# Modulation columns at the head of an adaLN block: which engine makes which scale column, and in what order its chunks are loaded

## The edit

GpSimd makes the scale column of chunk 0, and VectorE those of chunks 1, 2 and 3. TensorE takes chunk 0's scale column up between the second and the third transposed tile. Chunks 1 and 2 of wmod are issued ahead of q's weights. GpSimd, and no longer ScalarE, makes the high part of q's weights of head 0. VectorE's order of work is rearranged, the last block of the first gate row moves behind q's and k's low parts, and the warm-up has 44 matmuls instead of 48.

```diff
-WARM_UP = 48
+WARM_UP = 44
-DVE_COLS = (2, 3)
-POOL_COL = 1
+DVE_COLS = (1, 2, 3)
...
             for k in range(KT):
                 sp.dma_start(cols_in[:, k, :, :, :], wmod_cols[k, :, :, :, :]).then_inc(d_cols[k], 16)
-                if k == 0:
+                if k == 2:
                     load_w0(0)
...
-            pool.wait_ge(d_cols[POOL_COL], 16)
+            pool.wait_ge(d_cols[0], 16)
             pool.wait_ge(s_cs, 1)
-            pool.tensor_tensor(part.rearrange("p (j m) -> p j m", j=KT), cols_in[:, POOL_COL, :, SCALE1, :],
+            pool.tensor_tensor(part.rearrange("p (j m) -> p j m", j=KT), cols_in[:, 0, :, SCALE1, :],
...
-            split_wqk(0, [0])
-            pool.wait_ge(d_w0[1], 16)
-            pool.tensor_copy(w_hl[:, 0, HI, D:2 * D], wqkv_raw[:, 0, 1, :, :].rearrange("p k n -> p (k n)")).then_inc(s_wkhi0, 1)
-            pool.wait_ge(s_wkhi0, 1)
-            split_part(0, 1).then_inc(s_wqklo, 1)
+            for a in range(2):
+                pool.wait_ge(d_w0[a], 16)
+                pool.tensor_copy(w_hl[:, 0, HI, a * D:(a + 1) * D],
+                                 wqkv_raw[:, 0, a, :, :].rearrange("p k n -> p (k n)")).then_inc(s_w0hi, 1)
+                pool.wait_ge(s_w0hi, a + 1)
+                split_part(0, a).then_inc(s_wqklo, 1)
...
-            w0_hi(0)
             for k in range(KT):
                 act.wait_ge(s_xT, k + 1)
...
             mod1_cols(0)
-            col_part(2)
-            mod1_cols(1)
+            col_part(1)
+            col_part(2, lambda: mod1_cols(1))
             h_lo_first(0)
-            col_part(3, lambda: mod1_cols(2))
+            mod1_cols(2)
+            col_part(3)
+            h_lo_first(1)
             mod1_cols(3)
-            for k in range(1, KT):
+            for k in range(2, KT):
                 h_lo_first(k)
-            row_part(ROW_GA)
+            row_part(ROW_GA, range(KT - 1))
             q_lo(0)
             k_lo(0)
+            row_part(ROW_GA, [KT - 1])
...
-                steps = [(k, (w, HI)) for k in his for w in (LO, HI)] + [(k, (HI, LO)) for k in los]
+                steps = [(k, (w, HI)) for k in his for w in (HI, LO)] + [(k, (HI, LO)) for k in los]
...
             modulation_col(0, SHIFT)
-            modulation_col(0, SCALE1)
             for t in range(ST):
+                if t == 2:
+                    modulation_col(0, SCALE1)
                 if t < ST - 1:
                     pe.wait_ge(s_xn, t + 1)
...
             project_first_q([0], [0], True, False)
+            project_first_q([1], [], False, False)
             modulation_col(3, SCALE1)
-            project_first_q([1], [], False, False)
 
             first_k = (lambda p: w_hl[:, 0, p, D:D + DH]), (lambda p: hT_hl[:, p, 0, :])
-            pe.wait_ge(s_wkhi0, 1)
+            pe.wait_ge(s_w0hi, 2)
```

More of the change, by code:

```diff
@@ L163, in adaln_block @@
         s_const, s_ones, s_cs = sem("s_const"), sem("s_ones"), sem("s_cs")
-        s_colpart, s_colpool, s_cols, s_mod1 = sem("s_colpart"), sem("s_colpool"), sem("s_cols"), sem("s_mod1")
+        s_colpart, s_cols, s_mod1 = sem("s_colpart"), sem("s_cols"), sem("s_mod1")
         s_part, s_parthi, s_partlo, s_row, s_guard, s_rowdone = (sem("s_part"), sem("s_parthi"), sem("s_partlo"),
@@ L170, in adaln_block @@
         s_wqkhi, s_wqklo, s_wvhi, s_wvlo = sem("s_wqkhi"), sem("s_wqklo"), sem("s_wvhi"), sem("s_wvlo")
-        s_wkhi0 = sem("s_wkhi0")
+        s_w0hi, s_colpool = sem("s_w0hi"), sem("s_colpool")
         s_wogate, s_wohi, s_wolo = sem("s_wogate"), sem("s_wohi"), sem("s_wolo")
@@ L375, in split_wqk @@
                 for a in parts:
-                    pool.wait_ge(s_wqkhi, 2 * h + 1)
+                    pool.wait_ge(s_wqkhi, 2 * h - 1)
                     split_part(h, a).then_inc(s_wqklo, 1)
@@ L453, in _, with wv_hi0 @@
             act.activation(ones_r[:, :], ident[:, :], ACT.Copy, scale=0.0, bias=1.0).then_inc(s_ones, 1)
[L455 to L458, removed]
+            def wv_hi0():
+                act.wait_ge(d_w0[2], 16)
+                act.activation(w_hl[:, 0, HI, 2 * D:3 * D], wqkv_raw[:, 0, 2, :, :].rearrange("p k n -> p (k n)"),
+                               ACT.Copy).then_inc(s_wvhi, 1)
             def wqk_hi(h):
@@ L587, in _ @@
                 act.activation(hT_hl[:, HI, k, :], ps[k][:, :], ACT.Copy).then_inc(s_hhi, 1)
-            w0_hi(2)
+            wv_hi0()
             q_hi(0)
@@ L1129, in modulation_col @@
                     pe.wait_ge(s_mod1, k - 1)
-                if (k, a) == (POOL_COL, SCALE1):
+                if (k, a) == (0, SCALE1):
                     pe.wait_ge(s_colpool, 3)
```

## What the kernel has to compute

```python
mod = (silu(c) @ wmod).reshape(B, 6, 1, -1)
sa, ca, ga, sb, cb, gb = (mod[:, i] for i in range(6))
h = layernorm(x) * (1 + ca) + sa                 # x: 8 x 512 x 512
x = x + floor(ga) * attention(h, w_qkv, w_o)     # 16 heads of 128
h = layernorm(x) * (1 + cb) + sb
x = x + floor(gb) * ffn(h)                       # 1408 hidden, int weights and scales
```

## Where the time went without the edit

| what | before |
|---|---|
| median of 3 runs | 315.33 us (314.23 to 317.21) |
| profiled execution, its own time | 317.34 us |
| its span, slowest core (core 3) | 315.5 us |
| spans of the other seven cores | 310.5 to 311.2 us |
| PE busy, slowest core | 306.3 us, 97% of the span |
| DVE, ACT, POOL busy | 223.0, 185.0, 130.4 us |
| warm-up matmuls, core 3 | 48 in 7.54 us |
| one scale column on POOL (L408, L412) | 1.04 + 1.25 us |
| one scale column on DVE (L835, L840) | 0.35 + 0.75 + 0.35 us |
| high part of one 128x512 weight tile on POOL (L416) | 0.61 us |
| low part of one 128x512 weight tile on POOL (L370) | 1.26 us |

### One profiled run, no edit

One profiled execution on the slowest core, in us unless ns is written; L12 is line 12 of the kernel. 1 busy time (PEld: TensorE's weight loads), 2 busy tenths in 40 slices (PEclk: granted clock), 3 DMA queues, 4 the chain that ended last, 5 costly groups with the idle time before them and its releaser, 6 DMA issues.

```text
span 315.5 us, 4243 instructions; the slowest of 8 cores (310.5 to 315.5 us)
## 1 busy us (share of the span) xinstructions
PE 306.3 (97%) x1454; PEld 257.6 (82%) x1454; DVE 223.0 (71%) x389; ACT 185.0 (59%) x352; POOL 130.4 (41%) x115
## 2 busy tenths in 40 slices
PE   7889999999999999999999999999999999999993
PEld 7787888888888888888887888888887999888882
DVE  2547888887888868886788967667877958333334
ACT  3336676678666765858496675956682437253210
POOL 1153564698664645454545655462710210000002
PEclk9959999999999999999999999999999999999998
DMA  7981691274551953376133541400310009400003
GB/s 186 292 317 39 192 309 35 66 238 119 211 199 33 334 162 100 97 277 185 47 135 101 198 146 45 145 0 3 148 51 0 2 0 358 143 0 2 1 2 135
DMA packets 12695, 39.90 MB, mean 126 GB/s; under 512 B 1792, under 2 KB 2048, under 8 KB 12160
## 3 DMA queue, kind: packets, MB, share of 16 engines
q1 hardware_dynamic: 12240, 39.21, 37.8%
q10 hardware_dynamic: 432, 0.40, 0.4%
HBM read 38.55 MB, written 1.05 MB: 125 GB/s over the span
## 4 chain that ended last, share of the span: by engine, by line
PE 92%; DMA 3%; POOL 1%; issue 1%; SPq 1%; POOLq 0%; DVE 0%
PE bank L1006 86%; DMA w_int<-wmod_cols 3%; PE bank L1022 2%; PE bank L1139 1%; PE bank L1084 1%; PE bank L1148 1%; SPq L298 1%; PE bank L1116 0%; POOL res L443 0%; POOL silu L412 0%; POOL silu L408 0%; PE bank L1087 0%; PE bank L1112 0%; PE bank L1135 0%; POOLq L78 0%
## 5 line engine op out<-in xcount | busy, mean ns | idle before, releaser
L1006 PE MATMUL bank<-hT_hl,w_hl 128*128 128x512 f32 (+1 forms) x676 | 153.3, 383 | 0.0
L1006 PEld LDWEIGHTS bank<-hT_hl,w_hl 128*128 128x128 f32 x676 | 123.5, 188 | 24.8 <-issue 0.4
L370 POOL TENSOR_TENSOR w_hl<-wqkv_raw,w_hl 128x512 fp32r<-128x512 f32 x48 | 61.7, 1300 | 35.7 <-ACT w_hl L464 30.0
L1006 PE MATMUL bank<-wo_hl,v_hl 128*128 128x512 f32 x208 | 50.0, 391 | 0.0
L495 ACT ACTIVATE bank<-bank,neg_max 128x512 f32<-128x512 f32 x62 | 40.7, 656 | 12.4 <-DVE neg_max L709 12.4
L1006 PE MATMUL bank<-k_hl,q_hl 128*128 128x512 f32 x192 | 46.2, 390 | 0.0
L1006 PEld LDWEIGHTS bank<-wo_hl,v_hl 128*128 128x128 f32 x208 | 38.9, 188 | 8.1
L709 DVE TENSOR_REDUCE neg_max<-bank 128x1 f32<-128x512 f32 x64 | 42.0, 688 | 1.3 <-PE bank L1006 1.2
L1006 PEld LDWEIGHTS bank<-k_hl,q_hl 128*128 128x128 f32 x192 | 36.0, 188 | 7.5
L391 POOL TENSOR_TENSOR wo_hl<-wo_raw,wo_hl 128x512 fp32r<-128x512 f32 x16 | 20.6, 1295 | 30.2 <-ACT wo_hl L478 30.2
L396 POOL TENSOR_TENSOR v_hl<-v_sum,v_hl 128x512 fp32r<-128x512 f32 x15 | 19.4, 1296 | 25.5 <-ACT v_hl L525 25.3
(11 more groups left out here) (140 smaller groups left out, 393.4 us busy)
## 6 DMA issues: line engine op xcount, KB each, us to landing
w_int<-wffn SPq DMA_DIRECT2D x15, 768.0 KB, 5.6
wqkv_raw<-wqkv SPq DMA_DIRECT2D x15, 512.0 KB, 4.3
wqkv_raw<-wqkv SPq DMA_DIRECT2D x18, 256.0 KB, 3.6
wo_raw<-wo SPq DMA_DIRECT2D x16, 256.0 KB, 3.1
hF<-wmod_rows SPq DMA_DIRECT2D x3, 1024.0 KB, 6.0
wqkv_raw<-wffn SPq DMA_DIRECT2D x3, 768.0 KB, 4.9
w_int<-wmod_cols SPq DMA_DIRECT2D x4, 512.0 KB, 11.3
res<-x SPq DMA_DIRECT2D x4, 256.0 KB, 4.4
```

The lines of the kernel that those rows point to most:

```text
L370: return pool.tensor_tensor(w_hl[:, h % 2, LO, cols], wqkv_raw[:, h % 2, a, :, :].rearrange("p k n -> p (k n)"), as_f32(w_hl[:, h % 2, HI, ...
L1006: ins = pe.matmul(out_, lhsT_hl(left), rhs_hl(right), start=start and n == 0, stop=stop and n == len(passes) - 1)
```

## Expected

TensorE's fixed order, fed by the wmod chunks, bounds the head, and one core sets the time. Its span falls from 315.5 to 311.7 us; plus 1.84 us outside the span gives 313.5 us, range 311.6 to 316.2.

## On the chip

New time over old: 1.0059, so slower.

| what | before | changed |
|---|---|---|
| median of 20 runs | 314.46 us | 316.94 us |
| ratio, changed to before | | 1.0059 (95% interval 1.0039 to 1.0080) |
| span, slowest core of the profiled execution | 315.5 us | 314.9 us |
| spans of all eight cores | 310.5 to 311.2, one at 315.5 us | 311.9 to 314.9 us |
| first transpose begins, over the cores | 11.35 to 11.95 us | 12.72 to 13.65 us |

The change makes the kernel 0.6% slower. Some executions of either kernel are in a slower state (one near 360 us in each 20), so the ratio is taken from the others and puts the loss at 1.9 us, while the medians over all 20 lie 2.48 us apart. With 20 runs the median of before is 314.46 us and not the 315.33 us of the first three, so the one slow core of the earlier trace rows was a worse case than the usual one.

The account below looks back on a forecast made before the run.

Parts of the forecast that it names:

- GpSimd makes the column for chunk 0: Head, ahead of the transposes: the prediction gave GpSimd's new sum for chunk 0 no time and no effect on VectorE.
- GpSimd's 2.3 us off chunk 1: Head, chunk 1's column: VectorE makes it in 1.45 us instead of GpSimd's 2.3, so most of TensorE's second wait goes.
- its 0.61 + 1.26 us on q's weights: Head, before q's products: GpSimd's work on q's weights should be just over when TensorE reaches q.
- The clock probably stays up: Head of a core like core 3: with waits of 1.03 and 1.32 us mostly gone, TensorE's clock probably does not fall.
- The way to the other side: Head: a shorter warm-up (0.6 us) and q's late weights leave gaps, clocks fall, 317.5 us; slower by over 1%: chance 0.09.
- the 4.4 to 6 us of a fall: Head, one or more cores: time lost if TensorE's clock falls as it did on core 3.
- a wait for q's late weights: Head, before q's products: q's weights come later, and a wait for them could leave a gap; no separate size given.
- An ordinary core reaches q at 17.3 us or so and gains 0.2 to 0.4 us: Head, cores without a clock fall: q's products begin at 17.3 us instead of core 0's 17.48, gaining 0.2 to 0.4 us.
- The wait for VectorE's column of chunk 2: Head, before q's products: in the new order TensorE waits about 0.4 us for this column.
- The starting point: Whole kernel: profiled slowest core at 315.5 us, with the median of before 2 us below the profiled execution's time.
- 311.7 us for the slowest of eight cores: Whole kernel: the slowest core's span falls from 315.5 to 311.7 us if no clock falls.

## Afterwards

### Why the prediction was wrong

The prediction said 313.5 us, a gain of 1.8 us on the 315.33 us known then. Measured were 316.94 us against 314.46 us, 0.6% slower. **The main cause: GpSimd's sum for chunk 0 now runs at the same moment as VectorE's chain of small layer norm operations, and makes three of them last 1.87 us instead of 0.48 us on the slowest core. That delays the transposes, leaves TensorE idle, and in the profiled execution its clock drops on six of eight cores.** With the same three GpSimd operations put behind VectorE's work (and chunk 0's column on TensorE in both) the kernel took 314.72 us instead of 316.76 us: 2.04 us for the overlap alone. The whole loss is 1.9 us by the ratio of 1.0059 and 2.48 us by the medians, so the overlap is all of it or most of it.

- *GpSimd makes the column for chunk 0: no term at all.* This is the step that failed, and it failed by silence. The prediction took GpSimd's 2.3 us off chunk 1 and counted its 0.61 + 1.26 us on q's weights, but put the new sum for chunk 0 at nothing, and VectorE's chain of 0.16 us operations, which it now runs beside, at its old length. On the slowest core that chain grew by 1.4 us, and over the cores the transposes began at 12.72 to 13.65 us instead of 11.35 to 11.95.
- *The clock probably stays up.* Wrong. The waits that it was worked out from, for chunk 1 and for GpSimd's sum after 13.4 us, are indeed gone from TensorE on the slowest core, but a new one of 1.87 us stands ahead of the transposes, behind one of 1.58 us for chunk 0. With TensorE kept busy there by extra warm-up matmuls the clock stayed at 1.00 until 25 us on all cores, and the kernel took 315.04 us: 1.9 us of the 2.48 us between the medians pass through the clock. The other 0.6 us stayed although no clock fell there.
- *The way to the other side: gaps in which the clock falls, 317.5 us.* That a fall of the clock would cost the time was right, where it would come from was not, and that 317.5 lies near 316.94 is luck: 313.5 us and the 4.4 to 6 us of a fall make 317.9 to 319.5 us. The gaps named were four warm-up matmuls fewer and a wait for q's late weights. Four warm-up matmuls fewer, put into the kernel before alone, gave 314.76 us and a ratio of 1.0002. And in the changed kernel the clock of the slowest core fell before 13.4 us, ahead of any product that needs q's weights. The gap that matters was not in the list.
- *An ordinary core reaches q at 17.3 us or so and gains 0.2 to 0.4 us.* Not seen. The wait for VectorE's column of chunk 2 was about 0.4 us as forecast, but the two cores whose clock held reached q at 18.69 and 18.99 us and had spans about 1 us longer than before. With chunk 0's column back on TensorE and all the rest of the change kept, q began at 17.59 to 19.57 us and the ratio was 1.0000 (0.9984 to 1.0016). TensorE's wait for GpSimd was exchanged for others; where each tenth went was not resolved by these runs.
- *The starting point.* 315.33 us was the median of three runs, and the profiled core at 315.5 us had an unusually long fall of the clock, 4.4 us above its neighbours. Twenty runs give 314.46 us, so 0.9 us of the forecast gain were never there to be had. And 311.7 us for the slowest of eight cores was not worked out from anything: with chunk 0's column back on TensorE, and the loss gone, the slowest core still took 311.7 to 313.3 us in ten runs.

The Trainium skill, "SBUF — State Buffer", section "SBUF: two separate sides", says that VectorE and GpSimd share a pair of ports by an exclusive lock: whichever of a GpSimd operation and a VectorE operation in a two-port mode, or with two SBUF inputs where GpSimd's reads SBUF too, starts first has it for the whole instruction, and the other waits. The traces agree: the VectorE operations held by GpSimd's product end within 0.03 us of it on the cores shown (11.20 and 11.18 us on the slowest core), and small ones between two GpSimd operations keep their 0.16 us. With GpSimd's work put behind the chain, VectorE's sums that take their second tensor from PSUM kept their 0.75 and 0.35 us beside it. By that rule the longer chain could have been foreseen, as each GpSimd instruction may hold one link of it until its end; the fall of the clock does not follow from it.

### What to carry to other kernels

Before work goes to an idle GpSimd, look at what VectorE does at that very moment: a chain of 0.16 us operations pays up to the length of each GpSimd instruction that runs beside it. A large operation can be held too: with GpSimd's operations added to the kernel before, VectorE took 1.03 us instead of 0.55 to normalise a 128x512 tile. The same sum begun some 2.5 us later was free here, beside VectorE operations that take one tensor from PSUM. And where TensorE's order has its first real dependence behind the warm-up, count the idle time ahead of it on all cores, not on one. The 0.9 us of work that the change took off TensorE ahead of that wait were no gain: 316.94 us with them gone, and 316.76 us with them back and GpSimd's operations in the same place. Take the base from many runs when one core in eight decides the time.

### What the runs showed of the hardware that was not expected

- A VectorE operation of 128x4 elements took 0.99 us instead of 0.16 beside a GpSimd product of 1.04 us, and 0.57 to 0.58 us beside a GpSimd addition of 0.73 us. It is not only operations with two tensors: in the run with TensorE kept busy, a TENSOR_SCALAR with one tensor input was held as well, on core 6:

```profile
10.10 1.04 POOL L407 TENSOR_TENSOR silu<-w_int,cS 128x512 f32<-128x512 f32 x1 [8.50 <-DMA w_int<-wmod_cols]
...
10.22 0.95 DVE L675 TENSOR_SCALAR rstd<-var 128x4 int32<-128x4 int32 x1
```

- Cores differ in one execution of one program: in the changed kernel six of eight fell to the 1.2 GHz level after TensorE had been idle ahead of chunk 0's column and again ahead of the transposes (1.58 and 1.87 us on core 1), two did not (0.86 and 1.57 us on core 5). The six paid with their spans: 313.6 to 314.9 us against 311.9 and 312.0 us. A shorter fall can be free: with 44 warm-up matmuls in the kernel before, two cores were at the 1.2 GHz level for a while between 11.4 and 16.9 us and ended at 311.9 and 311.7 us, like their neighbours. The Trainium skill, "TensorE: Matmul & The Clock Gate", section "What's actually happening", says that the gate follows how busy TensorE has been recently; the traces agree, as every fall in the head came behind idle time of TensorE, and filling it kept the clock at 1.00 there. Idle time did not always bring a fall: in the kernel before with GpSimd's operations added, core 2 stood idle for 2.43 us ahead of the transposes at a clock of 1.00.
